# A fused four-block kernel: the second score tile of the first layer's attention moves ahead of another batch's down projection

### Which function is being tuned?

```python
x = x + tanh(g_xattn[0]) * L0_xattn(layernorm(x), ctx)   # 16 heads of 16, softmax over 77 keys
x = x + tanh(g_ffn[0])   * L0_ffn(layernorm(x))          # fp4-quantised gate/up (704) and down
x = x + tanh(g_xattn[1]) * L1_xattn(layernorm(x), ctx)   # 16 heads of 64, rotary, length mask
x = x + tanh(g_ffn[1])   * L1_ffn(layernorm(x))          # 256 -> 1024, gelu, -> 256
```

### What was edited?

Only the orders change. On TensorE `a_s1` goes ahead of `a_d00 a_d01`, and the block `a_hT1 b_y10 b_y11` becomes `b_y10 a_hT1 b_y11`. On VectorE `a_s1` goes ahead of `a_d0` and `b_y0`. On ScalarE `a_s1` goes ahead of `a_hT1`. Every wait stays; `a_hT1` on TensorE waits among others for VectorE's `a_d0`, and `a_d10` for ScalarE's `a_hT1`.

```diff
 ORDER_PE = (
-    "b_o1:2 b_pt6:2 b_pt7:2 a_T:0 b_o2:2 a_q:0 b_o3:2 a_hT0:1 a_s0:0 b_y00:2 b_y01:2 a_d00:1 a_d01:1 a_s1:0 a_hT1:1 "
-    "b_y10:2 b_y11:2 a_d10:1 a_d11:1 a_pt0:0 a_pt1:0 a_pt2:0 a_pt3:0 a_pt4:0 a_pt5:0 a_o:0 b_fT:2 a_y0:0 a_y1:0 b_T:1 "
+    "b_o1:2 b_pt6:2 b_pt7:2 a_T:0 b_o2:2 a_q:0 b_o3:2 a_hT0:1 a_s0:0 b_y00:2 b_y01:2 a_s1:0 a_d00:1 a_d01:1 b_y10:2 "
+    "a_hT1:1 b_y11:2 a_d10:1 a_d11:1 a_pt0:0 a_pt1:0 a_pt2:0 a_pt3:0 a_pt4:0 a_pt5:0 a_o:0 b_fT:2 a_y0:0 a_y1:0 b_T:1 "
 ORDER_DVE = (
-    "a_st:0 a_gu3:1 a_nm:0 a_hr0:1 a_hq1:1 a_he1:1 a_s0:0 a_hr1:1 a_d0:1 b_y0:2 a_s1:0 a_m0:0 b_y1:2 a_m1:0 a_d1:1 "
+    "a_st:0 a_gu3:1 a_nm:0 a_hr0:1 a_hq1:1 a_he1:1 a_s0:0 a_hr1:1 a_s1:0 a_d0:1 b_y0:2 a_m0:0 b_y1:2 a_m1:0 a_d1:1 "
 ORDER_ACT = (
-    ... a_hT0:1 a_s0:0 a_hT1:1 a_s1:0 a_pt0:0 ...
+    ... a_hT0:1 a_s0:0 a_s1:0 a_hT1:1 a_pt0:0 ...
```

More of the change, by code:

```diff
@@ L1754 @@
 ORDER_ACT = (
-    "b_pt6:2 b_pt7:2 a_T:0 b_oT0:2 b_oT1:2 b_oT2:2 a_q:0 b_oT3:2 a_hT0:1 a_s0:0 a_hT1:1 a_s1:0 a_pt0:0 a_pt1:0 a_pt2:0 a_pt3:0 a_pt4:0 a_pt5:0 "
-    "a_oT:0 b_fT:2 b_T:1 b_e0:2 a_fT:0 a_gu0:0 b_e1:2 a_gu1:0 b_e2:2 b_e3:2 b_s0:1 a_gu2:0 b_s1:1 a_gu3:0 b_pt0:1 "
-    "b_pt1:1 b_pt2:1 b_pt3:1 b_pt4:1 b_pt5:1 ")
[3 rows of a table added]
 ORDER_POOL = (
```

### What does the profiler show before the change?

The page is one execution under the profiler, slowest core; times in us unless marked ns, Lnnn a source line. Parts: engine busy times, 40 slices in busy tenths (PEclk is TensorE's granted clock), DMA queues, the critical chain, the costliest instruction groups (busy, mean ns, idle before and its releaser), DMA issues.

```text
span 1370.7 us, 24159 instructions
## 1 busy us (share of the span) xinstructions
PE 1283.7 (94%) x8852; PEld 978.0 (71%) x8852; DVE 1049.6 (77%) x2022; ACT 492.9 (36%) x900; POOL 325.9 (24%) x297
## 2 busy tenths in 40 slices
PE   6988997999999999999999999999999999999887
PEld 5564675677777777777868687777777777777675
DVE  5687887879787888787887878787888887878441
ACT  3441331334333434334243433333334343343231
POOL 0010013131413132232222231314141322322120
PEclk9899998999999999999999999999999999999899
DMA  8828341001010101010010101010101010100000
GB/s 211 211 59 189 118 135 24 13 1 43 1 42 0 40 1 30 12 30 12 14 27 0 41 0 41 0 41 0 41 0 40 1 30 12 30 12 17 10 9 8
DMA packets 95572, 52.93 MB, mean 39 GB/s; under 512 B 66321, under 2 KB 90177, under 8 KB 95282
## 3 DMA queue, kind: packets, MB, share of 16 engines
q1 hardware_dynamic: 91442, 49.26, 14.4%
q10 hardware_dynamic: 4096, 3.22, 0.8%
HBM read 32.28 MB, written 20.18 MB: 38 GB/s over the span
## 4 chain that ended last, share of the span: by engine, by line
PE 43%; issue 30%; POOL 10%; DVE 8%; DMA 4%; ACT 2%; SPq 2%; POOLq 0%; DVEq 0%; ACTq 0%
PE psB L867 25%; PE psA L867 14%; POOL AR L618 5%; PE psB L870 3%; POOL AR L624 1%; POOL AR L625 1%; DVE sm L1542 1%; ACT AR L653 1%; DMA xa<-in_x 1%; DVE nm L1531 1%; DVE AR L1533 1%; DMA scr_v<-v 1%; DMA kp<-scr_k 1%; DMA xb<-in_L_xattn_W_v 1%; POOL XB L609 1%
## 5 line engine op out<-in xcount | busy, mean ns | idle before, releaser
L618 POOL TENSOR_TENSOR AR<-AR,rl 128x1232 f32<-128x1232 f32 x64 | 143.3, 2248 | 616.7 <-DVE rl L1544 616.7
L653 ACT ACTIVATE AR<-psB 77x512 f32<-77x512 f32 (+2 forms) x256 | 131.9, 566 | 189.9 <-PE psB L870 151.1
L870 PE MATMUL psB<-ident,AR 128*77 128x128 f32 (+2 forms) x1024 | 141.8, 281 | 24.4 <-POOL AR L618 15.6
L870 PEld LDWEIGHTS psB<-ident,AR 128*77 128x77 f32 (+2 forms) x1024 | 112.0, 144 | 65.3 <-issue 20.5
L867 PE MATMUL psB<-wo,AR 128*128 128x256 f32 x640 | 149.0, 384 | 1.6
L867 PEld LDWEIGHTS psB<-wo,AR 128*128 128x128 f32 x640 | 117.9, 190 | 22.6 <-ACT AR L653 5.0
L778 ACT ACTIVATE AR<-AR 128x1232 f32<-128x1232 f32 x64 | 78.8, 1231 | 150.7 <-DVE AR L1533 150.7
L867 PE MATMUL psB<-AR,wexp 128*128 128x256 f32 x512 | 122.0, 389 | 0.7 <-ACT AR L653 0.7
L867 PE MATMUL psB<-wcon,AR 128*128 128x256 f32 x512 | 117.3, 383 | 0.9 <-ACT AR L846 0.9
L1531 DVE TENSOR_REDUCE nm<-psA 128x16 f32<-128x1232 f32 x64 | 91.1, 1423 | 31.1 <-PE psA L867 31.1
L867 PE MATMUL psA<-xT_b,wq 128*128 128x256 f32 x512 | 113.9, 381 | 0.0
(11 more groups left out here) (163 smaller groups left out, 1988.9 us busy)
## 6 DMA issues: line engine op xcount, KB each, us to landing
scr_k<-AR SPq DMA_DIRECT2D x24, 308.0 KB, 2.8
v<-scr_v SPq DMA_DIRECT2D x16, 308.0 KB
kr<-scr_k SPq DMA_DIRECT2D x16, 308.0 KB, 3.6
xa<-in_x SPq DMA_DIRECT2D x16, 256.0 KB, 3.0
out<-XB SPq DMA_DIRECT2D x16, 256.0 KB, 2.2
scr_v<-v SPq DMA_DIRECT2D x12, 256.0 KB, 3.2
kp<-scr_k SPq DMA_DIRECT2D x16, 154.0 KB, 2.9
scr_v<-xb SPq DMA_DIRECT2D x6, 256.0 KB, 2.8
```

What stands on the lines that cost most here:

```text
L618: nc.gpsimd.tensor_tensor(p_[t], p_[t], bc(rl[:, t, :].rearrange("p (r h) -> p r h", r=4), 3, K), ALU.mult).then_inc(s.pn, 1)
L653: nc.scalar.activation(dst, src, ACT.Copy).then_inc(s, 1)
L870: return nc.tensor.transpose(out_, in_, ident[0:rows, 0:rows])
```

### How long did it take before?

| | before |
|---|---|
| median of 3 runs | 1375.42 us |
| profiled execution | 1372.47 us, span 1370.7 us |
| PE busy | 1283.7 us (94%) |
| DVE busy | 1049.6 us (77%) |
| ACT busy | 492.9 us (36%) |
| POOL busy | 325.9 us (24%) |
| granted TensorE clock | 0.98 |

### What did the forecast say?

TensorE was taken to bound the kernel, waiting 0.83 us per pass ahead of a_pt3 for GpSimd. Starting the second product 0.2 to 0.35 us earlier over 14 passes gave 3 to 5 us: 1371.5 us, range 1365.5 to 1377.5.

### Faster or slower?

Change in run time: -0.56%.

| | before | after | ratio, 95% interval |
|---|---|---|---|
| first comparison, 20 runs each | 1378.6 us (1371.47 to 1388.63) | 1371.92 us (1365.64 to 1377.16) | 0.9944 (0.9927 to 0.996) |
| second comparison, 23 and 10 runs | 1375.2 us (1369.2 to 1382.35) | 1371.79 us (1365.23 to 1376.46) | 0.9966 (0.994 to 0.9992) |

The account below looks back on a forecast made before the run.

Parts of the forecast that it names:

- The wait shrinks only in part: TensorE's wait ahead of a_pt3: falls from 0.83 to some 0.55 us, the second product starting 0.2 to 0.35 us earlier.
- The extra switch: TensorE, between matmuls and transposes around a_hT1: b_y11 ends perhaps 0.1 us later than before.
- The strongest way to the other side: At a_hT1: waiting for a_d0's later residual, plus switching, could cost half a microsecond net per pass, 1382 us; slower 0.12.
- The sum: Whole kernel: the shorter wait at a_pt3 over 14 passes gives 3 to 5 us, so about 1371.5 us.

### Why the time came out as predicted, and where that was luck

**The main cause.** The kernel is faster because TensorE waits 0.51 instead of 0.83 us, in each pass, for GpSimd's product of the second score tile; 14 passes make some 3 to 4 us of about 1375. With the first layer's second score tile earlier, the softmax sum of tile 0 is ready earlier, and GpSimd's first product ends 1.25 us before the second begins, where before the two ran back to back and the first held the second up. That GpSimd was the bound is shown by moving VectorE's sum of tile 1 ahead of the residual in the kernel before: it changed nothing (ratio 1.001, 0.998 to 1.004; the wait stayed at 0.83 us).

**The wait shrinks only in part: right.** The early score tile started without a wait, and VectorE's subtraction of it ended 2.35 us earlier, counted from the first score tile. The prediction said that most of the two microseconds would be lost again, because the sum of tile 1 stands behind a residual whose matmuls end no earlier, and that the wait would fall to some 0.55 us. It fell to 0.51. With that sum ahead of the residual in the changed kernel the wait was gone and the kernel took 1362.33 us (ratio 0.9911, 0.9879 to 0.9943), so that order was all that was left of it.

**The extra switch: right.** Dividing the output matmuls around the transposes was put at 0.1 us. The last of these matmuls ended 13.66 us after the start of the first score tile instead of 13.53.

**The strongest way to the other side: it did not come, and the division is why.** The prediction feared that the transposes of the hidden layer would wait for a residual which VectorE now does later. In the changed kernel that residual ends at 703.30 and the transposes begin at 704.13, without a wait, as half of the output matmuls come first. With these matmuls left undivided in the changed kernel TensorE waited 1.08 us there in each pass, and the kernel took 1389.54 us, slower than before (ratio 1.0096, 1.0067 to 1.0125).

**The sum: its mechanism held, and its size fits one of two comparisons.** The prediction summed 3 to 5 us. From the first score tile to the transposes of the second tile a pass takes 18.20 instead of 18.47 us; 14 times 0.27 us are 3.8 us. The second comparison has 3.4 us between the medians. The first has 6.7, and its interval (0.9927 to 0.996) leaves out the 3.8 us, which would be 0.997. The changed kernel took the same time in both (1371.92 and 1371.79 us); it was the kernel before that took 1378.6 us in one and 1375.2 in the other.

The times go with TensorE's granted clock. Of the 23 runs of the kernel before in the second comparison, the four with a mean clock of 0.973 took 1377.87 to 1382.35 us and the seven with 0.979 took 1370.4 to 1374.91. Two lines of one slope, time against clock, through these 23 runs and the 30 of the changed kernel lie 2.8 us apart (95% interval 1.9 to 3.6). So at an equal clock the change is worth, as an estimate, about 3 us, the low end of the sum. A higher clock that the shorter wait itself may bring is left out of that estimate. For the twenty runs of the kernel before in the first comparison no clock was kept, so why they were slower stays open.

The two profiled executions of the first comparison, 4.5 us apart, show the clock at work. From the first score tile of batch 2 to that of batch 15, 13 passes, the kernel before takes 946.83 us and the changed one 940.38; of these 6.45 us, 13 times 0.27 are 3.5 us, and two long passes of the kernel before carry about the rest. These are passes of the kernel before: stretch, length, busy time of PE, PEld (TensorE's weight loads), DVE, ACT and POOL, granted clock, and the DMA's share and rate:

```profile
401.86:476.07 74.21, 71.90 (x522) 55.12 (x521) 58.96 (x112) 27.31 (x49) 19.99 (x18) 0.98 0.08 19
476.07:548.57 72.50, 70.27 (x522) 54.56 (x521) 58.94 (x112) 27.27 (x49) 20.00 (x18) 1.00 0.08 19
548.57:622.65 74.08, 71.90 (x522) 55.18 (x521) 58.95 (x112) 27.30 (x49) 19.99 (x18) 0.98 0.08 19
```

In each of the two TensorE is busy 1.6 us longer, with as many instructions and the same waits for GpSimd and ScalarE, at a lower clock. On the other side the changed kernel came to the first score tile of batch 2 2.04 us later (258.86 instead of 256.82), at a mean clock of 0.93 instead of 0.95 up to there. Whether the shorter wait also makes such passes rarer stays open: none of the 13 passes was of this kind in two profiles of the changed kernel, but none was either in the kernel before with only VectorE's sum moved, which has the full wait of 0.83 us. That one took 942.72 us for the 13 passes, 2.3 us more than the changed kernel.

**The level, and luck.** The prediction took its start from 1375.42 us, the median of three runs. Twenty runs gave 1378.6 and the twenty-three of the second comparison 1375.2, so this level alone was uncertain by as much as the gain. That 1371.5 lies within half a microsecond of the first comparison's 1371.92 is partly luck: for that comparison the start was 3.2 us too low and the gain 2.8 us too small, and the two cancel. In the second comparison both fit.

**Reading the busy share.** The Trainium skill says on its page Trainium Kernel Development and Optimization, under Performance Expectations, that the busy time of matmuls is a bad measure of how close a kernel is to its limit, as they are pipelined. No run here shows the pipelining. The profiles do show that busy time is not work done: the two long passes above count 71.90 us for as many matmuls as the 70.27 us of the pass between them. The gain of the change is in the idle time, which fell from 87.0 to 81.8 us in the two profiles, while the matmuls are busy 94% before and after (1283.7 and 1284.4 us).

### What carries over to other kernels?

When a piece is moved earlier, follow it through every engine's fixed order to where it is used: here a 2.35 us lead at VectorE became 0.29 us at GpSimd, because one sum stood behind a residual that waited for unmoved matmuls, and only a second move (the remaining wait of 0.51 us in each pass) collected the rest. The same move can be worth nothing alone and much together with another: VectorE's sum of tile 1 moved by itself gave a ratio of 1.001, and after the change it took the wait of 0.51 us out of each pass. And where a piece must wait for something that became later, put other work ahead of it: half of an output projection there saved a wait of 1.08 us in each pass.

### What was not expected of the hardware?

The granted clock of TensorE fell inside a loop that keeps it busy. In the first of the two long passes above, the attention output of the first layer (weights of 128x32, behind waits of 0.83 and 0.87 us) took 3.55 us instead of the 1.93 us of the next pass; in the second it took 3.48 us. The timeline of the kernel before:

```profile
422.52 3.55 PE L867 MATMUL psB<-AR,v 128*32 128x256 f32 x32 [0.87 <-ACT AR L653]
...
496.72 1.93 PE L867 MATMUL psB<-AR,v 128*32 128x256 f32 x32 [0.87 <-ACT AR L653]
```

The stretch from 420.33 to 430.00 us has a mean granted clock of 0.82, so part of it ran at the lower of the two levels, 1.2 instead of 2.4 GHz. The Trainium skill gives these two levels on its page TensorE: Matmul & The Clock Gate, Part 1, and the rows agree: the group is 1.84 times as long. The same waits stand ahead of the group in the pass that kept its clock, so the waits alone do not decide it.

The end of the program, where no other batch is left to fill TensorE's waits, is where the profiled executions differ most. Two of the changed kernel agree to 0.2 us up to the first score tile of batch 15 (1199.24 and 1199.09 us), and then take 166.96 and 170.31 us to the end. Over the same stretch the kernel before took 167.05 us; with only the sum moved, an edit that is worth nothing in the loop, it took 174.01. The last part of both, first of the kernel before, then of the kernel with the sum moved:

```profile
1326.50:1370.70 44.20, 33.84 (x160) 26.46 (x160) 4.77 (x12) 11.44 (x22) 2.93 (x3) 0.88 0.04 12
```

```profile
1325.00:1376.10 51.10, 41.84 (x160) 31.07 (x159) 4.77 (x12) 11.55 (x21) 1.94 (x2) 0.72 0.02 6
```

The same 160 matmuls take 8.0 us more of TensorE's time (41.84 against 33.84) at a mean granted clock of 0.72 instead of 0.88, and the stretch is 6.9 us longer. That is more than the whole gain of the change.
